# Causal mask of the second image's key scores as selections on GpSimd instead of mask matmuls

**Profiler page.** How to read it: one execution, slowest core, us unless ns; L and a number is a source line. 1 busy time by engine, 2 the same in 40 slices (tenths; PEclk the granted TensorE clock), 3 DMA queues, 4 the chain that set the end, 5 groups by cost and what they waited for, 6 DMA issues and landing times. The chain is left out here.

```text
span 3256.7 us, 73793 instructions
## 1 busy us (share of the span) xinstructions
PE 2888.9 (89%) x27030; PEld 2580.8 (79%) x27030; DVE 1934.0 (59%) x4983; ACT 1320.6 (41%) x2996; POOL 936.8 (29%) x1645
## 2 busy tenths in 40 slices
PE   4899999999999968499999569998999999599999
PEld 4788878888888767499999457777777777499999
DVE  3777767777677557533333256776777776444443
ACT  1344444444444511133333135555555555233333
POOL 4433333333333247400000334433343443000000
PEclk8999999999999955599999779999999999899999
DMA  4666667666676453212112167776777776211111
GB/s 128 150 161 156 159 143 158 161 153 161 145 157 145 95 168 115 89 52 59 54 56 60 53 125 150 153 155 145 156 157 155 145 153 139 74 39 50 51 51 36
DMA packets 323505, 383.31 MB, mean 118 GB/s; under 512 B 57346, under 2 KB 293282, under 8 KB 310914
## 3 DMA queue, kind: packets, MB, share of 16 engines
q1 hardware_dynamic: 308738, 358.08, 47.4%
q0 software_dynamic: 9472, 19.38, 2.3%
q10 hardware_dynamic: 4992, 1.82, 0.3%
HBM read 247.55 MB, written 129.76 MB: 116 GB/s over the span
## 5 line engine op out<-in xcount | busy, mean ns | idle before, releaser
L642 DVE TENSOR_REDUCE a_mx<-a_ps_b 128x2 f32<-128x394 f32 (+1 forms) x1024 | 577.1, 564 | 228.0 <-PE a_ps_b L730 212.7
L452 ACT ACTIVATE a_probs<-a_ps_c 128x394 f32<-128x394 f32 (+1 forms) x1024 | 513.9, 507 | 317.9 <-PE a_ps_c L730 317.1
L770 PE MATMUL a_ps_work<-a_xs,a_wqk 128*96 128x394 f32 x1280 | 309.2, 373 | 80.4 <-DVE a_rest L624 43.9
L725 PE MATMUL a_ps_b<-a_KT,a_QT 96*128 96x197 bf16 (+1 forms) x3072 | 357.9, 226 | 20.4 <-DMA a_KT<-scratch 12.9
L725 PE MATMUL a_ps_c<-a_QT,a_KT 99*128 99x197 bf16 (+1 forms) x3072 | 361.6, 227 | 4.3 <-DMA a_QT<-a_mT 2.9
L770 PEld LDWEIGHTS a_ps_work<-a_xs,a_wqk 128*96 128x96 f32 x1280 | 201.8, 170 | 142.2 <-DVE a_rest L624 71.0
L730 PE MATMUL a_ps_b<-a_mask_q,a_ident_b 128*128 128x256 bf16 (+1 forms) x1024 | 303.1, 296 | 0.0
L730 PE MATMUL a_ps_c<-a_mask_k,a_ident_b 128*128 128x256 bf16 (+1 forms) x1024 | 300.8, 294 | 0.0
L725 PEld LDWEIGHTS a_ps_b<-a_KT,a_QT 96*128 96x128 bf16 (+1 forms) x3072 | 246.9, 108 | 54.2 <-DMA a_KT<-scratch 15.2
L725 PEld LDWEIGHTS a_ps_c<-a_QT,a_KT 99*128 99x128 bf16 (+1 forms) x3072 | 205.1, 107 | 85.1 <-issue 48.1
L394 POOL TENSOR_TENSOR a_parts<-a_rest,a_parts 96x788 bf16<-96x788 f32 x128 | 201.4, 1574 | 222.3 <-ACT a_parts L476 222.2
(11 more groups left out here) (182 smaller groups left out, 5558.2 us busy)
## 6 DMA issues: line engine op xcount, KB each, us to landing
scratch<-a_parts SPq DMA_DIRECT2D x384, 147.8 KB, 4.9
a_QT<-scratch SPq DMA_DIRECT2D x384, 147.8 KB
a_KT<-scratch SPq DMA_DIRECT2D x384, 147.8 KB
a_patches<-in_patches SPq DMA_DIRECT2D x99, 480.0 KB, 4.9
h_attn<-a_y SPq DMA_DIRECT2D x128, 96.0 KB
e_x<-sorted_x SPq DMA_DIRECT2D x37, 288.0 KB, 2.8
sorted_y<-e_y SPq DMA_DIRECT2D x37, 288.0 KB, 2.2
f_h<-h_attn SPq DMA_DIRECT2D x33, 288.0 KB, 3.0
```

What stands on the lines that cost most here:

```text
L452: nc.scalar.activation(dst[:, heads[0]:heads[0] + n], ps_c[k % 2][0:size, 0:n * width].rearrange("p (h q) -> p h q", h=n), ACT.Exp, scale= ...
L642: nc.vector.tensor_reduce(mx[0:size, g, t, heads[0]:heads[0] + n], ps_b[k % 2][0:size, 0:n * width].rearrange("p (h q) -> p h q", h=n), AX ...
L725: mm(bank[0:l1 - l0, n * width:(n + 1) * width], left[0:depth, hd, at + l0:at + l1], right[0:depth, hd, at + r0:at + r1], start=(n == 0), ...
L770: last = mm(ps_work[0:KC, 0:G], wqk[:, ws, c * KC:(c + 1) * KC].bitcast(F32R), xs[:, x, at:at + G].bitcast(F32R), start=(n == 0), stop=(n ...
```

**Old kernel.**

- median of 3 runs: 3262.37 us (3259.34 to 3262.66)
- profiled execution, its own time: 3258.57 us
- its span in the trace: 3256.7 us
- mean granted TensorE clock: 0.934
- TensorE (PE) busy: 2888.9 us, 89%
- VectorE (DVE) busy: 1934.0 us, 59%
- ScalarE (ACT) busy: 1320.6 us, 41%
- GpSimd (POOL) busy: 936.8 us, 29%

**Reference program.**

```python
# first attention (12 heads of 16 features); the second has no rotation and uses -1e9 for -inf
Q, K, V = rope(x @ W_q.T), rope(x @ W_k.T), x @ W_v.T
scores = einsum('bthd,bshd->bhts', Qh, Kh) / sqrt(16)
scores = where(triu(ones((t, t), bool), k=1), -inf, scores)
attn = softmax(scores, axis=-1)
out = einsum('bhts,bshd->bthd', attn, Vh).reshape(b, t, d) @ W_o.T
```

**Modification.** For the second image of each pair the mask matmul at the end of each key-score bank is left out, and the bank's last score matmul ends the bank. After the exponentials, three selections on GpSimd write zeros where the key lies behind the query: over heads 0 to 5 and heads 6 to 11 of `probs0[1]` (the first 128 query columns of each) and over all of `probs1[1]`. The product with the values of the second image waits for the three. The first image and all row scores keep the matmul.

```diff
+        SELECTS = 3
@@ GpSimd
+            def causal_weights(i, n):
+                if i is not None:
+                    exps, probs = ((3, probs0[1][:, 0:6, 0:P]), (6, probs0[1][:, 6:HEADS, 0:P]), (NS, probs1[1][:]))[n]
+                    pool.wait_ge(exp_done, NK * i + NS + exps)
+                    nc.gpsimd.affine_select(out=probs, in_=probs, compare_op=ALU.is_ge, fill=0.0, base=0,
+                                            pattern=[[0, probs.shape[1]], [1, probs.shape[2]]], channel_multiplier=-1)\
+                        .then_inc(causal, 1)
+
             for s in range(STEPS):
...
+                causal_weights(v, 2)
                 maxima(o, 1)
                 gather_ahead(0)
...
                 deviation(tile_at(s, 2))
+                causal_weights(o, 0)
                 gather_ahead(3)
                 deviation(tile_at(s, 3))
+                causal_weights(o, 1)
@@ TensorE, scores()
                 for n, hd in enumerate(heads):
-                    mm(bank[0:l1 - l0, n * width:(n + 1) * width], left[0:depth, hd, at + l0:at + l1], right[0:depth, hd, at + r0:at + r1],
-                       start=(n == 0), stop=False, skip_group_check=True)
+                    last = mm(bank[0:l1 - l0, n * width:(n + 1) * width], left[0:depth, hd, at + l0:at + l1],
+                              right[0:depth, hd, at + r0:at + r1], start=(n == 0), stop=(mask is None), skip_group_check=True)
+                if mask is None:
+                    return last
@@ TensorE, key_scores()
-                scores(ps_c[k % 2], k, KT[p], QT[p], SK + MROWS, ((P, TOK), (P, TOK), 0), mask_k, ((0, P), (0, TOK), 0)).then_inc(sk_ps, 1)
+                scores(ps_c[k % 2], k, KT[p], QT[p], SK + MROWS, ((P, TOK), (P, TOK), 0), mask_k if k < NS else None, ((0, P), (0, TOK), 0)).then_inc(sk_ps, 1)
@@ TensorE, weigh_values()
                 pe.wait_ge(exp_done, NK * i + NS * (g + 1))
+                if g == 1:
+                    pe.wait_ge(causal, SELECTS * (i + 1))
```

More of the change, by code:

```diff
@@ L200, in attention_phase @@
         mt_ps, mt_done, mrows_in = sem("mt_ps"), sem("mt_done"), sems("mrows_in", 2)
-        sk_ps, exp_done, av_ps, o_done, ot_ps = sem("sk_ps"), sem("exp_done"), sem("av_ps"), sem("o_done"), sem("ot_ps")
+        sk_ps, exp_done, causal, av_ps, o_done, ot_ps = sem("sk_ps"), sem("exp_done"), sem("causal"), sem("av_ps"), sem("o_done"), sem("ot_ps")
         inv_done, on_done, ont_ps, ont_done = sem("inv_done"), sem("on_done"), sem("ont_ps"), sem("ont_done")
```

**Forecast.** TensorE was taken to bound the attention; 65 us of removed masks, less a third for waits and VectorE slowdowns, left about 43 us gained. Forecast 3220 us, within 3192 to 3262 us.

**Effect.** New time over old: 0.9915, so faster.

The changed kernel takes 3231.62 us (median of four runs, 3223.1 to 3235.58) beside 3260.86 us of the kernel before; the ratio is 0.9915 with a 95% interval of 0.9891 to 0.9940. It is faster, by about 29 us, just under one per cent. The profiled execution took 3233.44 us with a span of 3231.7 us and a mean granted clock of 0.931; 512 matmuls fewer and 192 GpSimd instructions more are in it.

A forecast was written before the change was run, and what follows sets the result against it.

The forecast's parts named there:

- the removal of 65 us of TensorE's time: Second image's eight mask matmuls on TensorE: 6 x 0.11 + 2 x 0.18 = 1.02 us a pair, 65 us.
- The price of a mask: Mask matmul on TensorE holds it 0.11 us at 256 columns, about 0.18 us at 414, not a row's 0.27 us.
- TensorE bounds the attention: In both attentions TensorE is busiest: 568.40 and 539.88 of 600 us, against 433.45 and 422.19 on VectorE.
- The waits that were named: In a step's second half TensorE sooner meets waits for normalized rows and sums; no size of its own given.
- The selections fit into GpSimd's idle time: Three selections, at most 5.4 us a pair, fit GpSimd's wait for the maxima, about 10.9 us a pair.
- The road to a slower kernel: Each selection holds up one VectorE operation by 0.56 us and TensorE behind: 108 us, less 65, 3305 us; slower 0.14.
- The third that was taken off: Off the 65 us for TensorE's waits and VectorE copies slowed beside GpSimd, leaving about 43 us gained.

**Why the prediction was right, and which terms were off.**

The forecast was a gain of 43 us, to 3220 us, within 3192 to 3262. Measured were 3231.62 us and a gain of 29: the direction and the range held, the gain is two thirds of the one forecast. Forecast was the removal of 65 us of TensorE's time, of which a third, 22 us, was taken off for waits and for VectorE being held up. The main cause of the outcome: five of the eight mask matmuls taken from TensorE, banks 11 to 15 of the second image, shorten the median step by their full price, and the other three buy little. With only those five left out the kernel took 3229.39 us, 0.9915 (0.9900 to 0.9930) of before, the same ratio as the whole change with 0.9915 (0.9891 to 0.9940); with only the other three left out it took 3252.92 us, 0.9983 (0.9974 to 0.9992), a gain of 5.5 us where their price is 21 (0.33 us for each of 64 pairs).

**The price of a mask was right.** The prediction took 0.11 us for a mask of 256 columns, from the start of one matmul to the next, and not the 0.27 us that the profile's row gives from its start to its modelled end. The wide mask, estimated at 0.18 us, is 0.18 us in the rows. Five masks are 3 x 0.11 + 2 x 0.18 = 0.69 us, and the median step of the first attention became 0.66 us shorter. By the modelled durations of the rows the same masks would be about twice as dear.

**"TensorE bounds the attention" was too coarse.** It was taken from a busy share of 568.40 of 600 us, which is an average over steps. Behind banks 8 and 9 TensorE already waited for VectorE's residual sum (0.44 us in one step that was followed through both traces), before it could project the values; a mask taken away ahead of such a wait only lengthens it (0.66 us there). Over the kernel this wait grew from 45.9 to 58.8 us. Behind bank 10 it is the embedding, in the first attention, that waits for ScalarE to copy V out of the same bank: 3 such waits before, 31 after. The second attention has no embedding there, so bank 10 pays its 0.11 us in that attention alone. Of 1.02 us a pair, 0.33 us are lost so in the first attention and 0.22 in the second, 17 us over the 62 steps from one pair's first exponential to the next pair's, 31 in each attention; 62 x 1.02 - 17 leaves 46 us, which is what the median changes of the stretches between successive exponentials add up to.

**The waits that were named were half of it.** The prediction expected TensorE to meet waits for normalized rows and sums sooner. For the sums it did. No longer wait for normalized rows shows in the median step, only in the few steps that normalize four tiles of 128 tokens instead of three; the wait for the copy of V was not named.

**The selections fit into GpSimd's idle time, as forecast, at half the bound.** They take 2.74 us a pair where 5.4 us was the upper bound by proportion: the cost is not proportional, 292 ns for 128 elements (bf16) and 867 for 768 (fp32) is about 0.9 ns an element on top of some 0.18 us, an estimate from two forms; 828 elements took 1002 ns, 0.08 us above that line. No wait of TensorE for a selection was forecast; there are two, 3.1 us in all. With all selections left out (the second image's weights unmasked) an ordinary step was no shorter than with them, and the kernel took 3222.96 us.

**The road to a slower kernel exists, but only in a few steps.** Feared were 0.56 us for each selection on an operation of VectorE, 1.7 us a pair and 108 us in all. In the changed kernel's order on GpSimd the second and third selection stand behind the fourth tile's standard deviation, so they start just as VectorE starts the normalization that waits for it: that takes 0.91 us instead of 0.38, and the copy behind it 0.88 instead of 0.20. The step loses about 1.7 us, 1.2 of them in these two operations. But only two steps an attention have a fourth tile and selections, so the sum is 6.8 us, and besides these just one normalization and one copy in the whole execution ran beside a selection. That the selections miss VectorE's normalizations and copies in the other steps is in part luck: the prediction had not looked at what VectorE does at the moment when a selection starts. With the same selections put ahead of that deviation the two operations took 0.38 and 0.20 us again, and the kernel 3216.54 us.

On this the Trainium skill, page "SBUF — State Buffer", section "Who interferes with whom", says that GpSimd and VectorE's copies and tensor_scalar operations in their faster mode take one shared pair of ports as an exclusive lock for a whole instruction. The trace agrees, in that the slowed copy ends within about 0.1 us of the selections' end (433.86 + 0.88 = 434.74 beside 432.84 + 1.84 = 434.68 us in one step).

**What remains.** 46 us less 6.8 us leaves 39, and the 62 steps gained 29.6. The other 9.6 us lie in single steps, mostly about the first banks of a step, where TensorE waits for transfers: the maxima's rows and the stacked keys. They hardly come from the selections: in the trace of the kernel without any, the medians add up to 46.4 us and the 62 steps gained 36.8, so 9.6 us are missing there as well. Here the weight loads of the score matmuls, before:

```profile
PEld a_ps_b L725 <- DMA a_KT<-scratch: 15.2, 8, 5.5
...
PEld a_ps_c L725 <- DMA a_QT<-a_mT: 4.3, 7, 1.2
```

and after:

```profile
PEld a_ps_b L737 <- DMA a_KT<-scratch: 18.1, 13, 4.6
...
PEld a_ps_c L737 <- DMA a_QT<-a_mT: 8.1, 17, 1.2
```

They grew by 2.9 and 3.8 us: a step that ends sooner may meet the same transfers sooner. That this is a consequence of the change and not scatter of the transfers was not tested; they also differ from step to step without a pattern.

The third that was taken off rested on no sum. What the runs trace of its two reasons, 17 us of waits and 6.8 us of VectorE held up, is 24 us beside its 22, which is partly luck. The gain of 29 instead of 43 is thus mostly this remainder, and its cause is open.

**What to carry to other kernels.**

Price a removed matmul by the distance to the next start, and then ask for each place separately which wait comes next on that engine: here a saving ahead of a wait on another engine was given back there, and those behind the last such wait of the step arrived in full. When work moves to GpSimd, look not only for idle time but for what VectorE does at that moment, above all for operations that GpSimd itself releases; the order within GpSimd's queue can be free in most steps and cost in a few.

**What the runs showed of the hardware.**

A selection over 768 fp32 elements on 128 partitions takes GpSimd 867 ns, and one over 828 elements on 69 partitions 1002 ns. A VectorE normalization of 192 elements and a copy of 64 took 0.91 and 0.88 us beside it, 0.38 and 0.20 us alone, while the 31 of VectorE's maxima of 2 x 197 scores out of PSUM that ran wholly beside a selection took 568 ns in the mean, and those beside none 555.
